# Five differences and sums of a router's comparisons move from VectorE to GpSimd

### Which function is being tuned?

```python
def _forward(x, gw1, gb1, gw2, gb2, sw, sb, k1, kb1, k2, kb2):
    g = jnp.mean(x, axis=(2, 3))
    h = jax.nn.relu(g @ gw1.T + gb1)
    glog = h @ gw2.T + gb2
    slog = jnp.einsum('bchw,nc->bnhw', x, sw) + sb[None, :, None, None]
    logits = (glog[:, :, None, None] + slog) / TEMP
    weights = jax.nn.softmax(logits, axis=1)
    wt = jnp.moveaxis(weights, 1, -1)
    _, idx = lax.top_k(wt, TOPK)
    mask = jnp.sum(jax.nn.one_hot(idx, N_OPS, dtype=wt.dtype), axis=-2)
    w = wt * mask
    denom = jnp.maximum(jnp.sum(w, axis=-1, keepdims=True), EPS)
    w = jnp.moveaxis(w / denom, -1, 1)
    out = x * w[:, 0:1]
    out = out + _conv2d(x, k1, kb1, 1) * w[:, 1:2]
    out = out + _conv2d(x, k2, kb2, DIL) * w[:, 2:3]
    out = out + _avgpool3x3(x) * w[:, 3:4]
    return out
...
x = x + _L0_conv_ref(_gn(x), ...)
x = x + _L1_conv_ref(_gn(x), L1_conv_weight, L1_conv_bias)
```

### What was edited?

The three comparisons and the maxima stay on VectorE. The three differences and two sums of the comparisons are made by GpSimd, in a new function `rank`, called in the first tile of each step between the low part of layer 0 and the weighted additions. VectorE waits for its result ahead of masking the exponentials. The router now has 9 stages in place of 11 on VectorE, and the list of the first tile has two entries fewer.

```diff
--- before.py
+++ after.py
@@ -43,6 +43,7 @@
 STAT_AHEAD = 22
 X_LOADS = 4
 TURN = 4
+ROUTER_STEPS, BEATS_STEP = 12, 4
 X_TILES = 3
 
 PADW = 2
@@ -168,6 +169,8 @@
         lo_ready = [sem(f"lo_ready{k}") for k in range(2)]
         logits_ready = sem("logits_ready")
         router_step = sem("router_step")
+        rank_step = sem("rank_step")
+        rank_ready = sem("rank_ready")
         exp_in = sem("exp_in")
         exp_done = sem("exp_done")
         probs_ready = sem("probs_ready")
@@ -518,7 +521,7 @@
 
             def router_stages(g):
                 n, u = place(g)
-                s = Order(dve, router_step, g, 17)
+                s = Order(dve, router_step, g, ROUTER_STEPS)
                 dve.wait_ge(logits_ready, g + 1)
                 dve.wait_ge(gate_ready, n + 1)
                 bias = rbias[n % 2][:].rearrange("p (n o) -> p n o", o=1).to_broadcast([P, N_OPS, XCOLS])
@@ -533,26 +536,15 @@
                 s.mark(nc.vector.tensor_tensor(top[:], logit[:, 0:2, :], logit[:, 2:4, :], ALU.max))
                 yield True
                 s.wait()
-                s.mark(nc.vector.tensor_tensor(diff1[:], beats1[:, 1:N_OPS + 1, :], beats1[:, 0:N_OPS, :],
-                                               ALU.subtract))
-                s.mark(nc.vector.tensor_tensor(diff2[:], beats2[:, 2:N_OPS + 2, :], beats2[:, 0:N_OPS, :],
-                                               ALU.subtract))
                 s.mark(nc.vector.tensor_tensor(top[:, 0, :], top[:, 0, :], top[:, 1, :], ALU.max))
                 yield True
                 s.wait()
-                s.mark(nc.vector.tensor_tensor(diff1[:], diff1[:], diff2[:], ALU.add))
                 peak = top[:, 0:1, :].to_broadcast([P, N_OPS, XCOLS])
                 nc.vector.tensor_tensor(logit[:], logit[:], peak, ALU.subtract).then_inc(exp_in, 1)
                 yield True
                 s.wait()
-                s.mark(nc.vector.tensor_tensor(diff2[:], beats3[:, 3:N_OPS + 3, :], beats3[:, 0:N_OPS, :],
-                                               ALU.subtract))
-                yield True
-                s.wait()
-                s.mark(nc.vector.tensor_tensor(diff1[:], diff1[:], diff2[:], ALU.add))
-                yield True
-                s.wait()
                 dve.wait_ge(exp_done, g + 1)
+                dve.wait_ge(rank_ready, g + 1)
 
                 s.mark(nc.vector.scalar_tensor_tensor(expo[:], diff1[:], 0.0, expo[:], ALU.is_ge, ALU.mult))
                 yield True
@@ -662,8 +654,8 @@
             def step(s):
                 router = router_stages(s + 2) if has(s + 2) else nothing()
                 stages = ends(s)
-                order = (("residual", "router", "router", "sum", "router", "router", "sum", "early", "product",
-                          "product", "router", "product", "router", "late", "x"),
+                order = (("residual", "router", "router", "sum", "router", "sum", "early", "product", "router",
+                          "product", "product", "late", "x"),
                          ("residual", "router", "router", "sum", "router", "router", "sum", "router", "product",
                           "mid1", "router", "router", "product", "late1", "product", "x"))
                 for t in range(TU):
@@ -801,6 +793,22 @@
                 nc.gpsimd.tensor_tensor(dst[:, :, LO, :], scaled[layer][:], dst[:, :, HI, :],
                                         ALU.subtract).then_inc(lo_ready[layer], 1)
 
+            def rank(g):
+                s = Order(pool, rank_step, g, 4)
+                pool.wait_ge(router_step, g * ROUTER_STEPS + BEATS_STEP)
+                s.mark(nc.gpsimd.tensor_tensor(diff1[:], beats1[:, 1:N_OPS + 1, :], beats1[:, 0:N_OPS, :],
+                                               ALU.subtract))
+                s.mark(nc.gpsimd.tensor_tensor(diff2[:], beats2[:, 2:N_OPS + 2, :], beats2[:, 0:N_OPS, :],
+                                               ALU.subtract))
+                s.wait()
+                s.mark(nc.gpsimd.tensor_tensor(diff1[:], diff1[:], diff2[:], ALU.add))
+                s.wait()
+                s.mark(nc.gpsimd.tensor_tensor(diff2[:], beats3[:, 3:N_OPS + 3, :], beats3[:, 0:N_OPS, :],
+                                               ALU.subtract))
+                s.wait()
+                nc.gpsimd.tensor_tensor(diff1[:], diff1[:], diff2[:], ALU.add).then_inc(rank_ready, 1)
+                s.close()
+
             def add_weighted(k):
                 t = k % TU
                 pool.wait_ge(base_ready, k + 1)
@@ -814,6 +822,8 @@
                 for t in range(TU):
                     if has(s + SPLIT0):
                         low_part(0, s + SPLIT0, t)
+                    if t == 0 and has(s + 2):
+                        rank(s + 2)
                     if has(s):
                         add_weighted(s * TU + t)
                     for tile in split1_tiles(s, t):
@@ -842,7 +852,7 @@
 
             def logits_read(n, u):
 
-                pe.wait_ge(router_step, (n * NU + u + 2) * 17 + 1)
+                pe.wait_ge(router_step, (n * NU + u + 2) * ROUTER_STEPS + 1)
 
             def group_mean(layer, n):
                 pe.wait_ge(mean_in[layer], n + 1)
```

### Where does the old version spend its time?

The page is one execution under the profiler, slowest core; times in us unless marked ns, Lnnn a source line. Parts: engine busy times, 40 slices in busy tenths (PEclk is TensorE's granted clock), DMA queues, the critical chain, the costliest instruction groups (busy, mean ns, idle before and its releaser), DMA issues.

```text
span 4599.1 us, 205869 instructions
## 1 busy us (share of the span) xinstructions
PE 4355.5 (95%) x86720; PEld 2449.8 (53%) x86720; DVE 4052.6 (88%) x8955; ACT 2889.8 (63%) x4719; POOL 2421.2 (53%) x2052
## 2 busy tenths in 40 slices
PE   4889999999999999999999999999999999999996
PEld 2545555555555545555555555555655555555552
DVE  7999989889898988998989898899998999888861
ACT  3566666666666666666666666666666666666654
POOL 2545555555555545555555555555555555555542
PEclk9999999999999999999999999999999999999999
DMA  6668889898898888888888898888888888887865
GB/s 191 160 152 231 240 223 241 222 240 240 228 236 229 232 216 227 239 233 227 227 235 235 219 239 211 236 230 229 239 220 237 231 236 237 232 211 198 213 164 172
DMA packets 350701, 1018.55 MB, mean 221 GB/s; under 512 B 74608, under 2 KB 93264, under 8 KB 349776
## 3 DMA queue, kind: packets, MB, share of 16 engines
q1 hardware_dynamic: 349776, 1005.30, 82.8%
HBM read 257.38 MB, written 134.22 MB: 85 GB/s over the span
## 4 chain that ended last, share of the span: by engine, by line
PE 71%; DVE 19%; issue 6%; SPq 1%; DMA 1%; ACT 1%; POOL 1%; DVEq 0%; ACTq 0%; POOLq 0%
PE p_l L898 17%; PE p_dil L908 17%; PE p_v L898 16%; PE p_pool L918 11%; PE p_w L889 6%; PE p_misc L870 2%; DVE beats L531 2%; DVE image L591 2%; DVE bst L408 2%; DVE p_v L618 2%; DVE image L607 1%; DVE rw L624 1%; DMA seams<-norm 1%; DVE rw L630 1%; DVE diff L552 1%
## 5 line engine op out<-in xcount | busy, mean ns | idle before, releaser
L801 POOL TENSOR_TENSOR norm<-scaled,norm 128x512 f16<-128x512 f32 x1024 | 1136.8, 1110 | 1823.8 <-ACT norm L722 1823.8
L759 ACT ACTIVATE rw<-p_w 128x512 f32<-128x512 f32 x1536 | 869.7, 595 | 1471.0 <-PE p_w L889 1426.3
L898 PE MATMUL p_l<-norm,w_l 128*32 128x512 f16 x9216 | 1101.1, 381 | 43.5 <-DVE image L607 22.0
L908 PE MATMUL p_dil<-dil_wins,w_v 128*32 128x512 f16 x18432 | 1117.5, 383 | 9.7 <-issue 9.7
L898 PE MATMUL p_l<-seams,w_l 128*32 128x512 f16 x9216 | 1104.0, 381 | 7.2 <-issue 7.2
L898 PE MATMUL p_v<-seams,w_v 128*32 128x512 f16 x9216 | 1102.8, 381 | 3.3 <-issue 3.3
L898 PE MATMUL p_v<-norm,w_v 128*32 128x512 f16 x9216 | 1100.0, 381 | 5.4 <-issue 5.3
L712 ACT ACTIVATE scaled<-image,coef 128x512 f32<-128x512 f32 x1024 | 829.4, 810 | 109.7 <-POOL norm L801 69.6
L722 ACT ACTIVATE norm<-image,coef 128x512 f16<-128x512 f32 x1024 | 824.8, 805 | 6.0 <-DMA seams<-norm 4.9
L808 POOL TENSOR_TENSOR base<-base,rw 128x512 f32<-128x512 f32 x512 | 662.3, 1294 | 252.8 <-DVE rw L624 252.5
L918 PE MATMUL p_pool<-seams,w_pool 128*32 128x512 f16 x6144 | 766.5, 381 | 1.1 <-issue 1.1
(11 more groups left out here) (90 smaller groups left out, 5655.2 us busy)
## 6 DMA issues: line engine op xcount, KB each, us to landing
seams<-norm SPq DMA_DIRECT2D x832, 325.0 KB, 5.5
dil_wins<-norm SPq DMA_DIRECT2D x1856, 130.0 KB, 3.5
image<-in_x SPq DMA_DIRECT2D x256, 512.0 KB, 5.8
out_y<-image SPq DMA_DIRECT2D x256, 512.0 KB, 3.9
xs<-in_x SPq DMA_DIRECT2D x468, 256.0 KB, 6.1
seams<-norm SPq DMA_DIRECT2D x192, 260.0 KB, 4.4
dil_wins<-norm SPq DMA_DIRECT2D x192, 97.5 KB, 2.9
seams<-norm SPq DMA_DIRECT2D x192, 65.0 KB, 4.1
```

The lines of the kernel that those rows point to most:

```text
L759: nc.scalar.activation(rw[m][:], p_w[spread_bank(k % TU, m)][:], ACT.Copy, scale=UNSCALE[m]).then_inc(rw_ready, 1)
L801: nc.gpsimd.tensor_tensor(dst[:, :, LO, :], scaled[layer][:], dst[:, :, HI, :], ALU.subtract).then_inc(lo_ready[layer], 1)
L898: last = mm(dst[b * C:b * C + C, :, :], weights[:, kw, wp, tap * C:tap * C + C], rows, start=m == 0, stop=m == len(todo) - 1)
L908: last = mm(p_dil[b * C:b * C + C, :, :], w_v2[:, kw, wp, C * (b // 2):C * (b // 2) + C], win[:, (EVEN, ODD)[b % 2], t * QT:t * QT + QT, x ...
```

### What were the times without the change?

| | |
|---|---|
| time before, median of 3 | 4611.33 us (4607.89 to 4613.11) |
| the profiled execution's own time | 4600.95 us |
| its span | 4599.1 us |
| busy: TensorE / VectorE / ScalarE / GpSimd | 4355.5 / 4052.6 / 2889.8 / 2421.2 us |
| the first two differences, lines 536 and 538, on VectorE | 70.5 and 71.2 us |
| TensorE's weight loads waiting for the router's weights from ScalarE (line 889), between 600 and 4400 us | 48.5 us in 14 waits |
| TensorE's first weight loads of a step (line 879), "issue", same stretch | 101.0 us in 213 waits |
| GpSimd waiting for ScalarE's high part (line 801), same stretch | 1486.6 us in 451 waits |

### What was predicted before the run?

TensorE, busy 95% of the span, was taken to bound the kernel, with VectorE close behind at 88%. About 2 us back at each of 16 images and a little elsewhere, some 40 us, gave 4575 us, range 4510 to 4640.

### Faster or slower?

Slower: a run takes 0.56% more time than it did.

| | before | changed |
|---|---|---|
| time, median of 6 runs each | 4609.61 us (4599.81 to 4619.19) | 4634.15 us (4629.86 to 4644.25) |
| ratio | | 1.0056, 95% interval 1.0039 to 1.0073 |
| busy VectorE / GpSimd | 4052.6 / 2421.2 us | 4182.6 / 2979.8 us |

The change makes the kernel slower by 0.56%, some 25 us.

The account below looks back on a forecast made before the run.

Parts of the forecast that it names:

- The gain: VectorE, relieved of five operations, is 2 us ahead per step: about 2 us back at each of 16 images, some 40 us.
- One sum for every step: All 256 steps treated alike: VectorE loses much of its lead waiting for additions, but gaps before its next products make that up.
- The late additions: GpSimd's five operations, 0.4 us each, delay its two additions behind the low part; VectorE's sum waits about 0.8 us.
- The stretching of VectorE's operations: VectorE's operations on SBUF operands lengthen while GpSimd runs (713 ns against 369); masking of the exponentials would inherit that.
- The way to the other side: Late additions and stretched masking outlast VectorE's gaps, 0.3 us in each of 256 steps: 4688 us; chance of slower 0.22.

### Why was the prediction wrong?

The main cause of the outcome: the kernel got slower only in its first 18 steps, before layer 1 runs. There the changed kernel took 17.8 us a step in place of 14.8 and was 53.5 us behind at step 17; it ended some 25 us behind. In each of those steps GpSimd began the five operations only behind its low part (the 16-bit remainder of layer 0's input), for which it has to wait for ScalarE, so that the weighted additions behind them came about 2.5 us later; VectorE's sum and the router's weights came later with them, and TensorE waited up to 3.3 us for the weights, 48.6 us between 90 and 400 us against 16.6 before. With the five operations of these first units put back on VectorE, and only those, the kernel took 4579.65 us where the kernel before took 4603.71. With the five operations on GpSimd everywhere, but queued ahead of the low part in place of behind it, it took 4582.86.

- *The gain, some 40 us from VectorE's relief, most of it as 2 us at each of 16 images.* Roughly right in size, not in place. Leaving the five operations out on both engines gained 52 us, 9 of them in the first steps and some 43 behind them. TensorE's waits for the router's weights, about one for each image, shrank by 15 us only, about 1 us each. Of the 43 us, the change keeps some 24.
- *One sum for every step, with VectorE's gaps to make up the delay.* This is the step that failed. The forecast took 40 us from 4611 and came to 4575, which leaves about 4 us for all that GpSimd's work costs, because VectorE "has gaps before its next products". The step that it looked at and its waits came from the middle of the run, where TensorE has 17 us of work in a step and a result of VectorE or GpSimd that comes 2 or 3 us late finds it busy. In the first 18 steps TensorE has no layer-1 work, and those gaps weren't there: VectorE was idle for 0.3 us a step, busy for 97% of the stretch from 100 to 370 us, TensorE already waited for the router's weights, and the engines wait for each other in a ring, so that the delay came back in every step. The forecast had no term for these steps; measured, they cost 53.5 us, more than the whole gain.
- *The late additions.* The forecast gave GpSimd's five operations 2.0 us and let VectorE wait 0.8 us for the additions, to be made up later. They took about 2.5 us between the low part and the first addition. In the middle of the run the lateness was made up. In the first steps it was not: five such operations on data that nobody reads, in the same place of GpSimd's queue, made VectorE's sum wait 2.4 us a step and the first steps 18.0 us long.
- *The stretching of VectorE's operations.* Foreseen for the masking, and it came: 407 ns before, 992 after. It took in the sum of the exponentials (711 to 1188 ns), the cast (307 to 793) and the comparisons too, 688 us in all, so that VectorE was busier without the 558 us of work than with it. Yet the medians show no cost of it behind the first steps: with the first units' operations back on VectorE, that engine was still busy for 4160.2 us, and with the five operations queued ahead of the low part for 3680.3 us, and the two kernels took 4579.65 and 4582.86 us.
- *The way to the other side.* It named the right mechanism, late additions and a stretched masking, and spread it over the wrong steps: 0.3 us in each of 256, where it was about 3.1 us in each of the first 17 and none later. Its 4688 us was too much by 54 us. The range of 4510 to 4640 held the measured time; the direction was wrong.

What stays open: how much of the 3.1 us a step is the ring itself and how much is TensorE's clock, which was granted at 0.89 of full speed between 100 and 370 us against 0.98 before. The gap of 2.9 us begins before the clock falls, but no run took one without the other. For as many matmuls TensorE was busy 14.5 us a step in these steps against 13.0 before, so that by an estimate from these two the slower matmuls themselves are at most some 1.5 of the 3.1 us. Nor was it tried whether the wait for the rank alone, without late additions, would lose as much. And no run shows where the rest of the 43 us behind the first steps went, of which the change kept 24.

### What carries over to other kernels?

Before work is moved to an engine that is idle half the time, look where in its queue the idle time lies: GpSimd waited for ScalarE's high part ahead of the low part, not behind it, and with the same five operations behind that wait the kernel was 53 us behind at step 17, with them ahead of it 2. Make the sum for each stage of the pipeline by itself, the filling above all, where the engine that bounds the rest has less to do. And don't take busy time of VectorE as work where GpSimd can hold it up: it fell by 502 us when five instructions changed their place on GpSimd.

### What did the runs show of the hardware that was not expected?

- GpSimd's subtraction or sum of 128x128 float32 took 460 ns, where 128x512 took 1280 ns: a quarter of the size for more than a third of the time. Five of them, most waiting for the one before, took 2.5 us.
- VectorE's small operations with two SBUF operands, and its cast, ended about 0.1 us behind GpSimd's instruction that was running when they began: a cast of 0.22 us took 1.08. Of the 256 sums of 128x64 in the changed kernel, 243 began during a GpSimd instruction and took 1.26 us in the median, the 13 others 0.23. Operations with an operand in PSUM kept their time (744 and 746 ns for the same product in the two kernels), and so did the statistics of 128x512 (665 and 661 ns).
- GpSimd's extra 2.3 us a step, whose results nobody reads, made the whole kernel 3.3% slower (4754.9 us against 4603.71).
